# A 196-column matmul of experts, projection and prototype terms cut to 192 columns by turning the projection with four mirrors

**Profile.** How to read it: one execution, slowest core, us unless ns; L and a number is a source line. 1 busy time by engine, 2 the same in 40 slices (tenths; PEclk the granted TensorE clock), 3 DMA queues, 4 the chain that set the end, 5 groups by cost and what they waited for, 6 DMA issues and landing times.

```text
span 1251.8 us, 17841 instructions; the slowest of 8 cores (1242.8 to 1251.8 us)
## 1 busy us (share of the span) xinstructions
PE 1018.3 (81%) x6404; PEld 751.0 (60%) x6404; DVE 995.8 (80%) x2055; ACT 849.2 (68%) x757; POOL 511.0 (41%) x655
## 2 busy tenths in 40 slices
PE   7767667666776666666659999999999999999777
PEld 4323323322332232232229999999999999999744
DVE  8778777777787787787775778888988888889996
ACT  6777788777787787787766555566656555556435
POOL 8766777777777787777630000000000000000065
PEclk9988898898889999898888999999999999999979
DMA  8999999999999999999978898986666666666467
GB/s 244 311 292 323 316 314 315 321 320 318 315 304 323 312 322 321 321 311 323 307 262 273 269 279 278 283 257 226 227 227 229 222 222 220 221 224 226 136 235 295
DMA packets 114015, 345.56 MB, mean 276 GB/s; under 512 B 39160, under 2 KB 58904, under 8 KB 105736
## 3 DMA queue, kind: packets, MB, share of 16 engines
q1 hardware_dynamic: 97688, 338.65, 81.8%
q0 software_dynamic: 16128, 5.70, 2.6%
q10 hardware_dynamic: 112, 0.07, 0.0%
HBM read 228.56 MB, written 115.61 MB: 275 GB/s over the span
## 4 chain that ended last, share of the span: by engine, by line
PE 52%; DMA 34%; ACT 6%; DVE 5%; issue 1%; POOL 1%; SPq 1%; ACTq 0%; DVEq 0%; POOLq 0%
PE psum L517 40%; DMA taps_x_kept_then_mixture<-in_x 31%; PE psum L485 9%; ACT taps_x_kept_then_mixture L611 5%; DMA taps_x_kept_then_mixture<-in_x_last_col 2%; PE psum L537 1%; PE psum L549 1%; POOL taps_x_kept_then_mixture L317 1%; DVE taps_x_kept_then_mixture L734 1%; DVE taps_x_kept_then_mixture L848 1%; ACT n_conv_then_y_then_x_own L635 1%; DMA n_conv_then_y_then_x_own<-conv_scratch 0%; DVE stats L822 0%; PE psum L455 0%; PE psum L550 0%
## 5 line engine op out<-in xcount | busy, mean ns | idle before, releaser
L485 PE MATMUL psum<-taps_x_kept_then_mixture 128*64 128x392 f32 x2048 | 422.8, 561 | 203.2 <-ACT taps_x_kept_then_mixture L611 180.6
L517 PE MATMUL psum<-xperts_projection_linear,n_conv_then_y_then_x_own 128*128 128x196 f32 x3136 | 524.0, 330 | 3.6 <-ACT n_conv_then_y_then_x_own L652 3.5
L517 PEld LDWEIGHTS psum<-xperts_projection_linear,n_conv_then_y_then_x_own 128*128 128x128 f32 x3136 | 522.5, 191 | 4.9 <-issue 3.5
L485 PEld LDWEIGHTS psum<-taps_x_kept_then_mixture 128*64 128x64 f32 x2048 | 180.9, 152 | 407.5 <-issue 403.7
L611 ACT ACTIVATE taps_x_kept_then_mixture<-taps_x_kept_then_mixture 16x2688 f32<-16x2688 f32 x128 | 312.4, 2441 | 135.5 <-DMA taps_x_kept_then_mixture<-in_x 135.3
L734 DVE COPY taps_x_kept_then_mixture<-taps_x_kept_then_mixture 32x2688 f32<-32x2688 f32 x128 | 201.3, 1573 | 139.4 <-DMA taps_x_kept_then_mixture<-in_x 138.7
L774 DVE BATCH_NORM_STATS2 ept_and_stats_then_x_own<-n_conv_then_y_then_x_own 128x6 f32<-128x392 f32 x512 | 252.4, 555 | 7.1 <-ACT n_conv_then_y_then_x_own L635 3.1
L594 POOL TENSOR_TENSOR ept_and_stats_then_x_own<-ept_and_stats_then_x_own,affine 128x1568 f32<-128x1568 f32 (+2 forms) x5 | 14.1, 2845 | 548.9 <-DVE shift_rest L875 548.9
L652 ACT ACTIVATE n_conv_then_y_then_x_own<-n_conv_then_y_then_x_own,affine 128x1024 f32<-128x1024 f32 (+1 forms) x198 | 231.9, 1218 | 3.8 <-DMA n_conv_then_y_then_x_own<-conv_scratch 3.8
L317 POOL DMA_DIRECT2D taps_x_kept_then_mixture<-in_x x252 | 230.1, 918 | 2.0 <-DVE taps_x_kept_then_mixture L743 1.7
L635 ACT ACTIVATE n_conv_then_y_then_x_own<-psum 128x1568 f32<-128x1568 f32 x128 | 185.9, 1453 | 4.3 <-PE psum L485 4.2
(11 more groups left out here) (119 smaller groups left out, 449.9 us busy)
## 6 DMA issues: line engine op xcount, KB each, us to landing
taps_x_kept_then_mixture<-in_x SPq DMA_DIRECT2D x128, 784.0 KB, 13.9
conv_scratch<-n_conv_then_y_then_x_own SPq DMA_DIRECT2D x128, 680.0 KB, 13.2
n_conv_then_y_then_x_own<-conv_scratch SPq DMA_DIRECT2D x84, 1024.0 KB, 6.5
n_conv_then_y_then_x_own<-conv_of_last_columns SPq DMA_DIRECT2D x13, 1024.0 KB, 5.4
out<-taps_x_kept_then_mixture SPq DMA_DIRECT2D x15, 784.0 KB, 4.2
conv_of_last_columns<-taps_x_kept_then_mixture SPq DMA_DIRECT2D x12, 832.0 KB, 8.9
ept_and_stats_then_x_own<-in_x_own SPq DMA_DIRECT2D x7, 784.0 KB, 7.7
taps_x_kept_then_mixture<-in_x POOLq DMA_DIRECT2D x252, 18.0 KB, 6.6
```

The lines of the kernel that those rows point to most:

```text
L485: done = nc.tensor.matmul(psum[p % 2][h * POS:(h + 1) * POS, j * BANK:j * BANK + SUB], taps_at[:, block % 2, 2 * (p % BLOCK_PAIRS) + h, :] ...
L517: done = nc.tensor.matmul(unit_psum(u)[:, t, 0:COLUMNS], y[:, u % CV_SLOTS, g, t * P:(t + 1) * P], weights[:, g, :], start=g == 0, stop=g ...
```

**Timings so far.**

- time, median of 3 runs: 1262.47 us (1257.6 to 1298.12)
- time of the profiled execution: 1253.59 us
- its span on the slowest core (cores 1242.8 to 1251.8): 1251.8 us
- busy share: TensorE, weight load, VectorE, ScalarE, GpSimd: 81%, 60%, 80%, 68%, 41%
- mean DMA rate: 276 GB/s
- chain that ended last, by engine: TensorE 52%, DMA 34%, ScalarE 6%, VectorE 5%
- of it, the unit stage's matmul (L517): 40%
- of it, loads of the patches of x: 31%

**Task.**

```python
N, C, H, W = (32, 256, 56, 56); COUT = 256; E = 4; D = 64
y = conv_general_dilated(x, dw_w, (1, 1), ((1, 1), (1, 1)), feature_group_count=C)   # depthwise 3x3
y = relu(batchnorm(y, bn1_scale, bn1_bias))              # statistics over n, h, w
q = einsum('nchw,dc->ndhw', y, proj_w) + proj_b
q_norm2 = sum(q * q, axis=1)
p_norm2 = sum(prototypes * prototypes, axis=1)
qp = einsum('ndhw,ed->nehw', q, prototypes)
dist2 = q_norm2[:, None] + p_norm2 - 2.0 * qp
weights = softmax(-abs(gamma) * dist2, axis=1)           # over the 4 experts
expert_out = einsum('nchw,eoc->neohw', y, expert_w)
mixed = einsum('neohw,nehw->nohw', expert_out, weights)
out = relu(batchnorm(mixed, bn2_scale, bn2_bias) + x)
```

**Change tried.** The 64 columns of the projection are multiplied by four mirrors (Householder reflections), which leave the norm of q as it is and turn the four prototypes (minus the bias) so that prototype e has components only among the first four. The four linear columns of the weight matrix go, and 192 remain. The mirrors are found on the cores during the convolution stage: for mirror k, TensorE sums over partitions at pair 24, 40, 56 and 72, ScalarE takes a root, VectorE forms the mirror in small steps, and eight pairs later TensorE and VectorE apply it to the prototypes and the projection's rows. After the convolution stage the turned projection is transposed by TensorE into the weights. In each unit VectorE, which added a constant to the four linear columns, now multiplies the first four projected columns of each tile by a 4 x 4 matrix (8 x 4 x 4 products a partition in a unit of 8 tiles) and sums each group of five, of which the fifth is the constant. The load of the transposed projection goes, and some buffers are shared.

Declarations of the semaphores and of shared buffers are left out of the diff.

```diff
@@ -108,7 +108,10 @@
 UNITS = len(TILES_OF)
 CV_SLOTS = 3
 EXPERT_COLS = E * OWN
-COLUMNS = EXPERT_COLS + D + E
+COLUMNS = EXPERT_COLS + D
+SUM_AT = [24, 40, 56, 72]
+APPLY_AT = [p + 8 for p in SUM_AT]
+LEAST = 1e-30
 TILE_AT = BANK // 2
 FLUSHES = 16
 FLUSH_PAIRS = PAIRS // FLUSHES
...
@@ -205,13 +208,20 @@
         masks = sb("term_of_partition", [P, TERMS])
         tap_terms = sb("tap_terms", [P, C], bf16)
 
-        weights = sb("experts_projection_linear", [P, G, COLUMNS])
-        proj_rows = sb("projection_rows", [D, C])
+        weights = sb("experts_projection", [P, G, COLUMNS])
+        to_turn = sb("prototype_minus_bias_and_projection_rows", [D, E + C])
+        from_bias, proj_rows = to_turn[:, 0:E], to_turn[:, E:]
         proto_d = sb("prototypes_by_d", [D, E])
         proj_bias = sb("projection_bias", [D, 1])
-        from_bias = sb("prototype_minus_bias", [D, E])
         from_bias_sq = sb("prototype_minus_bias_squared", [D, E])
-        linear = sb("linear_of_q", [D, E])
+        turned = sb("turned_prototypes_by_component", [D, E, E])
+        to_sum, summed_rows = sb("square_and_pivot", [D, 2]), sb("norm_and_pivot", [D, 2])
+        below_pivot, tail = sb("rows_from_pivot", [D, 1]), sb("from_pivot_on", [D, 1])
+        norm, root, over_root = sb("norm_at_least", [D, 1]), sb("root_of_norm", [D, 1]), sb("norm_over_root", [D, 1])
+        sign, both_norms, minus_twice = sb("sign_of_pivot", [D, 1]), sb("both_norms", [D, 1]), sb("minus_two_over_square", [D, 1])
+        mirror, scaled_mirror = sb("mirror", [D, 1]), sb("mirror_scaled", [D, 1])
+        turn = sb("component_weights_of_distance", [P, E, E])
+        parts = sb("parts_of_distance", [P, TILES, E, E + 1])
         ones = sb("ones", [D, P])
         term_ones = sb("ones_at_terms", [TERMS * TERM_AT, P], bf16)
         shift_terms = sb("shift_in_terms", [TERMS * TERM_AT, BANK_TILES[0], OWN], bf16)
...
@@ -223,7 +233,8 @@
         gam = sb("gamma_signs", [P, 3])
 
         mv1 = sb("mean_var_by_position", [P, PAIRS, 2])
-        off_mean = sb("off_mean", [P, PAIRS])
+        off_mean = sb("mirror_repeated_then_off_mean_then_norm_of_output", [P, PAIRS])
+        mirror_repeated = off_mean[0:D, 0:D]
         off_mean_sq = sb("off_mean_squared_then_var_about_channel_mean", [P, PAIRS])
         spread = off_mean_sq
         half_mean = sb("mean_of_half_everywhere", [P, P])
...
@@ -358,7 +373,7 @@
             def load_param(i):
 
                 if i == 0:
-                    sp.dma_start(proj_rows[:, :], proj).then_inc(params_in, 16)
+                    sp.dma_start(proj_rows, proj).then_inc(params_in, 16)
                 if i == 1:
                     sp.dma_start(proto_d[:, :], protoT).then_inc(params_in, 16)
                 if i == 2:
...
@@ -367,13 +382,10 @@
                     sp.dma_start(gam[:, 0:1], gamma.partition_broadcast(P)).then_inc(params_in, 16)
                 if i == 4:
                     sp.dma_start(weights[:, :, 0:EXPERT_COLS], experts.rearrange("(g p) n -> p g n", g=G)).then_inc(params_in, 16)
-                if i == 5:
-                    sp.dma_start(weights[:, :, EXPERT_COLS:EXPERT_COLS + D],
-                                 projT.rearrange("(g p) n -> p g n", g=G)).then_inc(params_in, 16)
-                if i in (6, 7):
-                    sp.dma_start(bn1[:, i - 6, :], (bn1s, bn1b)[i - 6].rearrange("(g p) -> p g", g=G)).then_inc(params_in, 16)
-                if i in (8, 9):
-                    sp.dma_start(bn2[:, i - 8, :], (bn2s, bn2b)[i - 8].partition_broadcast(P)).then_inc(params_in, 16)
+                if i in (5, 6):
+                    sp.dma_start(bn1[:, i - 5, :], (bn1s, bn1b)[i - 5].rearrange("(g p) -> p g", g=G)).then_inc(params_in, 16)
+                if i in (7, 8):
+                    sp.dma_start(bn2[:, i - 7, :], (bn2s, bn2b)[i - 7].partition_broadcast(P)).then_inc(params_in, 16)
 
 
             for p in range(PAIRS):
...
@@ -480,6 +492,16 @@
                     pe.wait_ge(corner_first[s], CORNER_LOADS)
                 else:
                     pe.wait_ge(corner_in[s], CORNER_LOADS * (p // X_SLOTS))
+                if p in SUM_AT:
+                    k = SUM_AT.index(p)
+                    pe.wait_ge(turn_sum_ready, k + 1)
+                    nc.tensor.matmul(psum[p % 2][0:D, 0:2], ones[:, 0:D], to_sum[:, :], start=True, stop=True).then_inc(turn_summed, 1)
+                    pe.wait_ge(turn_sum_read, k + 1)
+                if p in APPLY_AT:
+                    k = APPLY_AT.index(p)
+                    pe.wait_ge(mirror_ready, k + 1)
+                    nc.tensor.matmul(psum[p % 2][0:D, 0:E + C], mirror_repeated, to_turn[:, :], start=True, stop=True).then_inc(mirrored, 1)
+                    pe.wait_ge(turn_applied, k + 1)
                 for j in range(COLS // SUB):
                     for h in range(2):
                         done = nc.tensor.matmul(psum[p % 2][h * POS:(h + 1) * POS, j * BANK:j * BANK + SUB],
...
@@ -492,11 +514,13 @@
 
 
             pe.wait_ge(fold_ready, 1)
+            pe.wait_ge(ident_ready, 1)
             fold = psum[1][:, 3 * BANK:4 * BANK]
             for g in range(G):
-                nc.tensor.matmul(fold[:, g * E:(g + 1) * E], proj_rows[:, g * P:(g + 1) * P], linear[:, :],
+                nc.tensor.matmul(fold[:, g * D:(g + 1) * D], proj_rows[:, g * P:(g + 1) * P], ident[0:D, 0:D],
                                  start=True, stop=True)
-            nc.tensor.matmul(fold[:, G * E:(G + 1) * E], ones[:, :], from_bias_sq[:, :],
+            nc.tensor.matmul(fold[:, G * D:G * D + E * E], ones[:, :], turned[:, :, :].rearrange("p e k -> p (e k)"), start=True, stop=True)
+            nc.tensor.matmul(fold[:, G * D + E * E:G * D + E * E + E], ones[:, :], from_bias_sq[:, :],
                              start=True, stop=True).then_inc(folded, 1)
 
 
...
@@ -635,6 +659,9 @@
                 nc.scalar.activation(stage[:, p % STAGE_SLOTS].rearrange("p (j q) -> p j q", q=SUB),
                                      psum[p % 2][:, :].rearrange("p (j q) -> p j q", q=BANK)[:, :, 0:SUB],
                                      ACT.Copy).then_inc(conv_kept, 1)
+                if p + 1 in SUM_AT:
+                    act.wait_ge(turn_norm_ready, SUM_AT.index(p + 1) + 1)
+                    nc.scalar.activation(root[:, :], norm[:, :], ACT.Sqrt).then_inc(turn_root_ready, 1)
                 if p + AHEAD < PAIRS:
                     copy_below(p + AHEAD)
 
...
@@ -746,11 +773,11 @@
             def prepare():
 
                 dve.wait_ge(params_in, 16 * N_PARAMS)
-                step(nc.vector.tensor_scalar(from_bias[:, :], proto_d[:, :], proj_bias[:, 0:1], None, ALU.subtract))
-                nc.vector.tensor_scalar(linear[:, :], from_bias[:, :], -2.0, None, ALU.mult)
+                step(nc.vector.tensor_scalar(from_bias, proto_d[:, :], proj_bias[:, 0:1], None, ALU.subtract))
+                nc.vector.memset(tail[:, :], 1.0)
                 nc.vector.tensor_scalar(gam[:, 1:2], gam[:, 0:1], -1.0, None, ALU.mult)
-                step(nc.vector.tensor_tensor(from_bias_sq[:, :], from_bias[:, :], from_bias[:, :], ALU.mult))
-                nc.vector.tensor_tensor(gam[:, 2:3], gam[:, 0:1], gam[:, 1:2], ALU.min).then_inc(fold_ready, 1)
+                step(nc.vector.tensor_tensor(from_bias_sq[:, :], from_bias, from_bias, ALU.mult))
+                nc.vector.tensor_tensor(gam[:, 2:3], gam[:, 0:1], gam[:, 1:2], ALU.min)
 
 
                 step(nc.vector.memset(half_mean[:, :], 0.0))
...
@@ -765,6 +792,47 @@
                 for term in range(TERMS):
                     nc.vector.memset(term_ones[term * TERM_AT:term * TERM_AT + 1, :], 1.0)
 
+
+            def find_mirror(k):
+
+                pivot, column = ident[0:D, k:k + 1], from_bias[:, k:k + 1]
+                dve.wait_ge(ident_ready, 1)
+                step(nc.vector.tensor_tensor(below_pivot[:, :], column, tail[:, :], ALU.mult))
+                nc.vector.tensor_tensor(to_sum[:, 0:1], below_pivot[:, :], below_pivot[:, :], ALU.mult)
+                nc.vector.tensor_tensor(to_sum[:, 1:2], column, pivot, ALU.mult).then_inc(turn_sum_ready, 1)
+                dve.wait_ge(turn_summed, k + 1)
+                nc.vector.tensor_copy(summed_rows[:, :], psum[SUM_AT[k] % 2][0:D, 0:2]).then_inc(turn_sum_read, 1)
+                dve.wait_ge(turn_sum_read, k + 1)
+                nc.vector.tensor_scalar(norm[:, :], summed_rows[:, 0:1], LEAST, None, ALU.max).then_inc(turn_norm_ready, 1)
+                step(nc.vector.tensor_scalar(sign[:, :], summed_rows[:, 1:2], 0.0, None, ALU.is_ge))
+                step(nc.vector.tensor_scalar(sign[:, :], sign[:, :], 2.0, -1.0, ALU.mult, ALU.add))
+                nc.vector.tensor_tensor(both_norms[:, :], norm[:, :], summed_rows[:, 0:1], ALU.add)
+                dve.wait_ge(turn_root_ready, k + 1)
+                step(nc.vector.reciprocal(over_root[:, :], root[:, :]))
+                step(nc.vector.tensor_tensor(over_root[:, :], over_root[:, :], norm[:, :], ALU.mult))
```

(50 more changed lines are left out.)

**Estimate beforehand.** VectorE was to replace TensorE as pace-setter of the unit stage, with DMA feeding the convolution stage. From 1262 us, plus 16 for units, plus 4 for mirrors, less 2 for overlap: 1280 us, 8 in 10 between 1265 and 1296.

**After the run.** Change in run time: +1.4%.

The changed kernel took 1276.15 us (median of five runs, 1272.13 to 1287.76). Against the kernel before on the same chip the ratio is 1.014, with a 95% interval of 1.0108 to 1.0172: 1.4% slower, some 17.6 us at 1260. (The ratio leaves out executions in which one die was disturbed; the kernel before had three of them in five, so its plain median, 1298 us, can't be compared.) The execution whose trace is shown took 1287.76 us, the longest of the five, with cores between 1263.7 and 1285.9 us.

The account below looks back on a forecast made before the run.

Parts of the forecast that it names:

- The cost of the new pair: VectorE in each unit: multiply 0.29 us and reduction 0.32 us delay the next instruction 0.56 us, 0.45 us more than before.
- The pace of plain units: Unit stage, units without statistics: VectorE's cycle becomes 5.36 us; some 50 units lose 0.07 us each, 3.5 us.
- Units with one statistics instruction: Unit stage: VectorE's cycle, 5.05 us of own work before, becomes 5.50 us; 32 units lose 0.2 us each, 6.5 us.
- The last 14 units: End of the unit stage, two or three statistics instructions each: about 0.45 us slower a unit, 6.5 us.
- TensorE alone at 5.20 us: Unit stage: with 192 columns TensorE alone could repeat a unit in 5.20 us instead of 5.31, near 10 us over 97 units.
- The mirrors, forecast at 4 us: Convolution stage: four mirrors delay VectorE's next patch copy, mostly hidden by full DMA queues; 0 to 10 us, likeliest 4.
- The 2 us taken off for overlap: Whole kernel: 2 us subtracted from the summed losses for what overlaps.
- 16 us for the unit stage: Unit stage: losses of plain, one-measurement and last 14 units, 3.5 + 6.5 + 6.5, about 16 us.

**Why the forecast's total came close, and which of its terms missed.**

**The main cause.** The change takes 4 of 196 columns from TensorE and gives VectorE a multiply of 128 elements and a reduction of 160 in place of an add of 32. VectorE waited 0.37 us at the start of a plain unit of 5.31 us and 0.26 us in a unit with one statistics instruction, of which 0.04 us stay as the gap between two instructions even when it needn't wait; the pair delays it by 0.45 us. So VectorE became the pace-setter, at 5.43 us for a plain unit and 5.54 to 5.72 us with one to three statistics instructions (0.45 less the 0.33 and 0.22 us that were free gives the 0.12 and 0.23 us by which the first two kinds grew), and the kernel became 1.4% slower (ratio 1.014, 1.0108 to 1.0172; 1276.15 us). With the old add put back and all else of the change kept (which leaves its distances wrong), the ratio is 0.9949 (0.9917 to 0.9982). With four columns of zeros given back to TensorE it is 1.0136 (1.0088 to 1.0183): the saved columns are worth nothing while VectorE is the slower one.

**The cost of the new pair, forecast at 0.45 us a unit: it held.** The multiply was put at 0.29 and the reduction at 0.32 us by a line through two other operations of VectorE (191 ns at 32 elements, 1224 ns at 1024), and the trace has 0.290 and 0.320 us, with 0.56 us from the first to the instruction behind them, against 0.11. The Trainium skill, in "VectorE: DVE Perf Modes", section "The TRN2 errata", gives (N + 151) / 0.96 ns for an fp32 tensor_tensor add of N elements, found exact at 512 and 2048. The estimate by it for 128 elements is 291 ns, and this trace agrees with 290.

**The pace of plain units, forecast at 5.36 us, measured 5.43.** This step failed in its size: the loss was put at 0.07 us a unit (5.36 less 5.31 is even only 0.05), and 0.12 came. VectorE's own work before was put at 4.91 us, from a unit with a statistics instruction. The durations named for the step from one to the other, 0.38 us of waiting instead of 0.69 us of measuring, would give 5.05 - 0.69 + 0.38 = 4.74, and with the pair 5.19 us: TensorE's 5.20 would then still set the pace of plain units. Durations are the wrong thing to subtract there. By starts, the sum of the exponentials begins 0.72 us after the last distance instruction with the measurement and 0.58 us without, and that gives the 4.91. Read directly from a plain unit it is 5.31 less the wait of 0.37, 4.94, and the gap of 0.04 us between the last add and the next multiply had been hidden in that wait: 4.94 + 0.04 + 0.45 = 5.43. Units with one statistics instruction were forecast at 5.50 and came at 5.54, for the same gap.

**The last 14 units, forecast 0.45 us slower each: the eight with two statistics instructions came 0.37 us slower, the five with three 0.41.** It was taken for granted that VectorE had no time to spare there. Before the change 0.13 us lay between the end of a unit's last add and the next unit's first instruction where two statistics instructions were taken, and 0.08 where three were, against the 0.04 that stay.

**TensorE alone at 5.20 us: it held,** 5.200 us with the old add put back. That kernel was 0.5% faster than the one before, 6 us (2 to 10 by the interval), where four columns less in every full unit are 10 us. In its profiled execution units 3 to 31 took 5.25 to 5.66 us by core, with ScalarE waiting for loads of the convolution. Why the loads were late isn't shown.

**The mirrors, forecast at 4 us (0 to 10): this step failed.** They cost nothing that can be measured. With the finding and applying of the mirrors left out the ratio is 1.0154 (1.0104 to 1.0204), with them 1.014; on one chip 1262.38 to 1268.36 us without them and 1261.64 to 1263.61 us with them and four columns of zeros. The convolution stage ended at 647.7 us before the change and 648.1 after. VectorE was away for 4.1 us at a mirror, as expected, and TensorE did wait for its steps, 3.6 to 4.3 us at three of the four. But these waits took the place of others: in 400 us of that stage TensorE's waits were 123.8 us in all, against 129.5 before, and those of VectorE's copy fell from 86.5 to 73.0 us. DMA fed the stage at a share of 0.99 before and 0.97 to 0.99 after, and it was 0.97 to 0.99 without mirrors too. The 2 us taken off for overlap had nothing to stand on either.

**The total.** Forecast were 16 us for the unit stage and 4 for the mirrors, less 2, on top of 1262: 1280 us, and 1276.15 came. The steady periods sum to 18.6 us for the unit stage, and the mirrors add nothing; 17.6 us is the measured difference at 1260 us. The unit stage was put too low and the mirrors too high, and these misses of opposite sign bring the sum close. That is luck, and no proof of the terms.

**Not in the forecast at all:** in the profiled execution of the changed kernel, the longest of its five, six cores ran units 3 to 31 at 5.53 to 5.74 us instead of the 5.44 of the other two, 3 to 9 us in all, with ScalarE waiting for loads of the convolution. On core 6 such a load took 8.8 us to land in the median, in 660 to 840 us, where it took 7.1 us in the kernel before. The changed kernels with 196 columns or without mirrors showed 5.43 to 5.52 in these units. Why it differs from run to run wasn't found out.

**The rival that the list of waits suggested.** In the changed kernel TensorE's weight loads waited 24.3 us for ScalarE's normalised input, which stands behind the exponential. With half of that work left out the wait for it disappeared and the ratio was 1.0119 (1.0070 to 1.0169), the plain unit 5.424 us. So the wait doesn't set the pace. It is best read as a consequence: ScalarE waits 165.9 us in the same window for VectorE's distances before its exponentials, and the normalised input stands behind them.

**What to carry to other kernels.**

Before moving work from the engine that sets the pace to another, take the other's spare time per repetition from its own idle rows, for each kind of repetition, and compare it with the start-to-start delay of the added instructions; here 0.22 to 0.33 us were free, the gap that stays taken off, and 0.45 was added. Small vector instructions cost by their fixed part, here 158 ns by the line through 191 ns at 32 elements and 1224 ns at 1024, so replacing one by two dependent ones is dear even with few elements. In a stage that waits for DMA, by contrast, small steps can be free although another engine waits for them: compare the sum of its waits, 123.8 us against 129.5 here, and not the single wait.

**What the runs showed of the hardware.**

TensorE's busy share didn't tell a bound stage from an unbound one: 100.00 of 100 us in the kernel before, where it set the pace with 605 records, and 100.00 of 100 us with the same 196 columns and VectorE setting the pace, with 587 records. The number of records in a window and the weight load's busy time (100.00 and 96.41 us) did tell. The Trainium skill, in "Perfetto Trace Analysis", section "Tensor Engine Instruction (MATMUL, LD_WEIGHTS)", says that the end of a matmul in the profile is estimated and not observed; these rows agree with it: the busy time stayed the same while the count fell by 3%.

Two small VectorE instructions without a wait between them start closer than the first one lasts: the 191 ns add and the reduction behind it are 0.11 us apart in the kernel before, while dependent instructions of about 190 ns, each behind a wait on a semaphore, are 0.22 to 0.23 us apart. By that difference the wait that the new pair needs costs about 0.1 us of the 0.45; this is an estimate, no run leaves the wait out.
